# Rounding of the last block's weights: the magic addition moved from GpSimd to VectorE, and VectorE's steps reordered

## The diff under test

The block maximum is taken of the raw values' magnitudes instead of the masked exponents, and the maximum (128x16) is masked afterwards. A piece's work on VectorE is cut in two, `block_limits` and `scaled`, with the clips of the piece before between them. The addition of the magic number goes from GpSimd to VectorE, and GpSimd keeps the subtraction alone. Semaphore counts follow. `mx_magic` stays for the activations.

```diff
     def loaded(self, sp, p):
...
-            sp.wait_ge(self.s_sub, 2 * (p - MX_RING + 1))
+            sp.wait_ge(self.s_sub, p - MX_RING + 1)
...
+    def block_limits(self, dve, p):
+
+        nc, at = self.chip.nc, 8 * p
+        _, r, c = self.piece(p)
+        am, mlow, lim, nlim = self.limits(p)
+        dve.wait_ge(self.s_wl[p % MX_RING], self.landed_before[p % MX_RING] + 16 * (p // MX_RING + 1))
+        nc.vector.tensor_reduce(am, by_block(self.raw[p % MX_RING][0:r, 0:c]), AX.X, ALU.max, apply_absolute_value=True)\
+            .then_inc(self.s_sc, 1)
+        dve.wait_ge(self.s_sc, at + 1)
+        nc.vector.tensor_scalar(am.bitcast(U32), am.bitcast(U32), EXPO, None, ALU.bitwise_and).then_inc(self.s_sc, 1)
+        dve.wait_ge(self.s_sc, at + 2)
+        nc.vector.tensor_scalar(mlow, am, 0.25 * 1.5 * 2.0 ** 22, None, ALU.mult).then_inc(self.s_sc, 1)
+        nc.vector.tensor_scalar(lim, am, 1.5, None, ALU.mult).then_inc(self.s_sc, 1)
+        nc.vector.tensor_scalar(nlim, am, -1.5, None, ALU.mult).then_inc(self.s_sc, 1)
+
     def scaled(self, dve, p):
-        _, r, c = self.piece(p)
-        dve.wait_ge(self.s_wl[p % MX_RING], self.landed_before[p % MX_RING] + 16 * (p // MX_RING + 1))
-        if p >= 2:
-            dve.wait_ge(self.s_sub, 2 * (p - 1))
-        mx_magic(self.chip.nc, dve, self.s_sc, 6 * p, self.raw[p % MX_RING][0:r, 0:c], self.ex[p % 2][0:r, 0:c],
-                 *self.limits(p), 1)
-
-    def rounded(self, pool, p):
-        nc = self.chip.nc
+
+        nc, at = self.chip.nc, 8 * p
         _, r, c = self.piece(p)
         src, ex = self.raw[p % MX_RING][0:r, 0:c], self.ex[p % 2][0:r, 0:c]
-        pool.wait_ge(self.s_sc, 6 * p + 6)
-        nc.gpsimd.tensor_tensor(src, src, ex, ALU.add).then_inc(self.s_sub, 1)
-        pool.wait_ge(self.s_sub, 2 * p + 1)
+        if p >= 2:
+            dve.wait_ge(self.s_sub, p - 1)
+        nc.vector.tensor_scalar(ex.bitcast(U32), src.bitcast(U32), EXPO, None, ALU.bitwise_and).then_inc(self.s_sc, 1)
+        dve.wait_ge(self.s_sc, at + 6)
+        nc.vector.scalar_tensor_tensor(out=by_element(ex), in0=by_element(ex), scalar=1.5 * 2.0 ** 22,
+                                       in1=per_element(self.limits(p)[1]), op0=ALU.mult, op1=ALU.max).then_inc(self.s_sc, 1)
+        dve.wait_ge(self.s_sc, at + 7)
+        nc.vector.tensor_tensor(src, src, ex, ALU.add).then_inc(self.s_sc, 1)
+
+    def rounded(self, pool, p):
+
+        _, r, c = self.piece(p)
+        pool.wait_ge(self.s_sc, 8 * p + 8)
         if p >= MX_OUT_RING:
             pool.wait_ge(self.s_t, p - MX_OUT_RING + 1)
-        nc.gpsimd.tensor_tensor(self.out[p % MX_OUT_RING][0:r, 0:c], src, ex, ALU.subtract).then_inc(self.s_sub, 1)
+        self.chip.nc.gpsimd.tensor_tensor(self.out[p % MX_OUT_RING][0:r, 0:c], self.raw[p % MX_RING][0:r, 0:c],
+                                          self.ex[p % 2][0:r, 0:c], ALU.subtract).then_inc(self.s_sub, 1)
...
     def steps(self, dve, pieces):
 
         for p in pieces:
-            self.scaled(dve, p)
+            self.block_limits(dve, p)
             if p:
                 self.clipped(dve, p - 1)
+            self.scaled(dve, p)
```

More of the change, by code:

```diff
@@ L1167, in __init__ @@
         self.s_sc = sem("mxw_scale_step")
-        self.s_sub = sem("mxw_round_step")
+        self.s_sub = sem("mxw_rounded")
         self.s_clip = sem("mxw_clip_step")
@@ L1212, in clipped @@
     def clipped(self, dve, p):
         _, r, c = self.piece(p)
-        dve.wait_ge(self.s_sub, 2 * p + 2)
-        dve.wait_ge(self.s_sc, 6 * p + 6)
+        dve.wait_ge(self.s_sub, p + 1)
+        dve.wait_ge(self.s_sc, 8 * p + 8)
         mx_clipped(self.chip.nc, dve, self.s_clip, 2 * p, self.out[p % MX_OUT_RING][0:r, 0:c], *self.limits(p)[2:])
```

## The program it belongs to

```python
def _quant_elem(x, mbits):
    emin = 0.0
    max_norm = (2.0 - 2.0 ** (-mbits)) * 2.0 ** EMAX
    ax = jnp.abs(x)
    e = jnp.floor(jnp.log2(jnp.maximum(ax, 2.0 ** (-30))))
    e = jnp.maximum(e, emin)
    step = jnp.exp2(e - mbits)
    q = jnp.round(x / step) * step
    return jnp.clip(q, -max_norm, max_norm)

def _mx_quant(x, mbits):                       # blocks of 32
    s = x.shape
    xb = x.reshape(s[:-1] + (s[-1] // BLOCK, BLOCK))
    amax = jnp.max(jnp.abs(xb), axis=-1, keepdims=True)
    shared_exp = jnp.floor(jnp.log2(jnp.where(amax > 0, amax, 1.0))) - EMAX
    scale = jnp.exp2(shared_exp)
    q = _quant_elem(xb / scale, mbits) * scale
    return q.reshape(s)
...
x = x + jnp.tanh(g_ffn[3]) * _L3_ffn_ref(_layernorm(x, axis=-1), L3_ffn_w_gate, L3_ffn_w_up, L3_ffn_w_down)
```

## Where the time went without the edit

| | before |
|---|---|
| median of 3 runs | 454.33 us |
| profiled execution, span of its slowest core | 459.3 us |
| spans of the eight cores in it | 448.4 to 459.3 us |
| VectorE busy (655 instructions) | 399.5 us, 87% |
| TensorE busy (2821) | 382.7 us, 83% |
| ScalarE busy (656) | 205.5 us, 45% |
| GpSimd busy (110) | 109.4 us, 24% |
| GpSimd's additions, L1206 x34 | 45.3 us |
| GpSimd's subtractions, L1210 x34 | 43.7 us |

### Its profile

The page is one execution under the profiler, slowest core; times in us unless marked ns, Lnnn a source line. Parts: engine busy times, 40 slices in busy tenths (PEclk is TensorE's granted clock), DMA queues, the critical chain, the costliest instruction groups (busy, mean ns, idle before and its releaser), DMA issues.

```text
span 459.3 us, 7551 instructions; the slowest of 8 cores (448.4 to 459.3 us)
## 1 busy us (share of the span) xinstructions
PE 382.7 (83%) x2821; PEld 247.8 (54%) x2821; DVE 399.5 (87%) x655; ACT 205.5 (45%) x656; POOL 109.4 (24%) x110
## 2 busy tenths in 40 slices
PE   3689889798898999998887792849966998958997
PEld 3435435355564566656675492723423768626865
DVE  4699989999997899898388999999999779998592
ACT  3266785979998998941210121204401111220210
POOL 2500000100000000004224544435525336243040
PEclk9757999989998999999798997959998788876888
DMA  5600932022102100205433762243111104100000
GB/s 114 231 17 13 311 108 71 0 70 69 37 34 69 44 15 1 69 1 206 133 166 121 208 210 60 80 151 131 41 39 46 46 2 100 33 16 1 1 1 23
DMA packets 15814, 35.51 MB, mean 77 GB/s; under 512 B 3105, under 2 KB 5025, under 8 KB 14882
## 3 DMA queue, kind: packets, MB, share of 16 engines
q1 hardware_dynamic: 15634, 31.89, 22.4%
q10 hardware_dynamic: 144, 3.15, 1.9%
HBM read 33.65 MB, written 0.26 MB: 74 GB/s over the span
## 4 chain that ended last, share of the span: by engine, by line
PE 40%; DVE 33%; ACT 12%; issue 10%; DMA 2%; POOL 2%; SPq 1%; DVEq 0%; ACTq 0%; POOLq 0%
PE bank L353 16%; PE bank L209 8%; DVE region_nf L1097 6%; DVE region_nf L1095 6%; ACT region_nf L394 5%; DVE region_nf L1103 4%; DVE region_nf L1110 4%; ACT region_nf L305 3%; PE bank L443 3%; DVE region_nf L341 2%; DMA region_scratch<-in_mask 2%; PE bank L494 2%; PE bank L418 1%; DVE region_scratch L1454 1%; ACT region_nf L487 1%
## 5 line engine op out<-in xcount | busy, mean ns | idle before, releaser
L341 DVE TENSOR_SCALAR region_nf<-region_nf 128x1536 f16<-128x1536 f32 x157 | 138.8, 952 | 7.3 <-ACT region_nf L305 5.8
L353 PE MATMUL bank<-region_nf 128*128 128x512 f16 x495 | 128.4, 400 | 9.2 <-ACT region_nf L394 6.6
L1206 POOL TENSOR_TENSOR region_nf<-region_nf 128x512 f32<-128x512 f32 (+2 forms) x34 | 45.3, 1332 | 226.6 <-DVE region_nf L1103 226.6
L353 PEld LDWEIGHTS bank<-region_nf 128*128 128x128 f16 x495 | 47.5, 101 | 65.9 <-issue 13.7
L209 PE MATMUL bank<-ones,ident 128*128 128x128 bf16 x962 | 74.0, 246 | 1.9 <-POOL nf_shift L260 1.9
L209 PEld LDWEIGHTS bank<-ones,ident 128*128 128x128 bf16 x962 | 69.2, 113 | 7.1 <-issue 2.9
L305 ACT ACTIVATE region_nf<-region_nf,nf_rec 128x64 f32<-128x64 f32 x240 | 60.8, 405 | 7.6 <-DVE nf_rec L292 7.6
L1110 DVE TENSOR_TENSOR region_nf<-region_nf 128x512 bf16<-128x512 bf16 (+2 forms) x68 | 58.1, 854 | 2.0 <-POOL region_nf L1210 0.8
L394 ACT ACTIVATE region_nf<-bank,nf_absmax_scaled 128x64 f32<-128x64 f32 x238 | 49.6, 392 | 12.2 <-PE bank L353 7.7
L1210 POOL TENSOR_TENSOR region_nf<-region_nf 128x512 bf16<-128x512 f32 (+2 forms) x34 | 43.7, 1285 | 2.7
L1255 ACT COPY region_nf<-bank 128x512 bf16<-128x512 bf16 (+1 forms) x22 | 12.7, 575 | 59.1 <-PE bank L1244 59.1
(11 more groups left out here) (273 smaller groups left out, 513.7 us busy)
## 6 DMA issues: line engine op xcount, KB each, us to landing
region_nf<-in_l_w SPq DMA_DIRECT2D x30, 256.0 KB, 3.7
region_nf<-in_l_wq ACTq DMA_DIRECT2D x1, 3072.0 KB, 11.8
region_nf<-in_l_wo SPq DMA_DIRECT2D x4, 768.0 KB, 5.2
region_nf<-in_l_w_gate SPq DMA_DIRECT2D x10, 256.0 KB, 2.7
region_nf<-in_l_w_up SPq DMA_DIRECT2D x10, 256.0 KB, 2.9
region_nf<-in_l_w_down SPq DMA_DIRECT2D x8, 256.0 KB, 2.9
region_l<-in_l_worg SPq DMA_DIRECT2D x1, 1024.0 KB, 9.7
region_l<-in_l_down SPq DMA_DIRECT2D x1, 1024.0 KB, 12.6
```

Of the source, the lines that this page charges most:

```text
L341: self.chip.nc.vector.tensor_scalar(side, self.raw[c % RAW_RING], BOUNDS[i], step, ALU.is_le if i < ZERO else ALU.is_gt, ALU.mult).then_in ...
L353: mm = self.chip.nc.tensor.matmul(self.chip.bank(5 + j), self.fold[:, i, :], self.sides[at % SIDE_RING][:, j * D:(j + 1) * D], start=(i == ...
L1206: nc.gpsimd.tensor_tensor(src, src, ex, ALU.add).then_inc(self.s_sub, 1)
```

## Measured

Faster: a run takes 4.3% less time than it did.

The kernel with the change takes 434.67 us (median of 4 runs, 432.47 to 436.68) against 454.31 us before (4 runs, 452.95 to 454.79). The ratio is 0.9568, with a 95% interval of 0.9533 to 0.9604: 19.6 us faster. The forecast was 446 us, 440 to 452.5: the direction held, the size did not.

What follows compares the result with a forecast made beforehand. VectorE was taken to bound the kernel from about 235 us on. Direct periods gain 10.5 us, casts lose 2, the last clip gives under 1, TensorE takes back perhaps a fifth: net about 8 us, 446 us predicted, range 440 to 452.5.

Steps and rivals of the forecast that it cites:

- VectorE bounds the part with the rounding, through what GpSimd holds up: From about 235 us on, VectorE busy 19.59 of 20 us; exclusion with GpSimd's add and subtract sets the 5.16 us piece period.
- The maximum hides beside GpSimd's subtraction, the small mask behind it is held: In each piece, the 1.02 us maximum was expected hidden under the subtraction; small mask and scalings were taken to be held.
- A direct period (one piece straight behind another) of 4.4 us instead of 5.16, 15 of them, 10.5 us in all: Some 15 of 34 pieces followed directly by another: new period 4.4 us, 0.7 less each, 10.5 us gained.
- A cast behind a piece still waits for the subtraction and turns the period from 5.48 to 5.9 us, a loss of 2 us: Five pieces followed by a cast: cast held, maximum no longer hidden, period 5.48 to about 5.9 us, 2 us lost in all.
- Behind other operations little changes: Pieces followed by sums, reciprocal or PSUM reads: little change claimed, no size given.
- TensorE takes back a fifth, since it fills its time with dummy products: Outside the clip wait at 351.01, TensorE fills its time with dummy products and takes back perhaps a fifth of the gain.
- the about 9.5 us that the forecast had before TensorE's fifth: Over the pieces: 10.5 us from direct periods, 2 us lost at casts, under 1 us from the last piece's clip.
- The strongest way to the other side, a held maximum and 461 us: If the subtraction holds the strided maximum: direct period 5.4 to 5.5 us, kernel near 461 us; slower by over 0.5%: chance 0.07.

## Looking back

### Why the prediction was right in direction and too small

The main cause of the 19.6 us (454.31 to 434.67 us, ratio 0.9568) is the order on VectorE: an operation that GpSimd does not hold up, the 1.02 us block maximum, now stands beside GpSimd's rounding, and those that it does hold up, the clips, the large exponent mask and the casts, stand elsewhere. With the order changed alone, both GpSimd operations kept, the kernel took 437.1 us, a ratio of 0.9635 (0.9558 to 0.9712): about five sixths of the gain. With the addition moved alone the ratio was 0.9951. With everything changed but the clips put ahead of the maximum again it was 1.0111. And with GpSimd out of the rounding altogether the new order was no gain but a loss, 454.2 us against 449.4 us for the old one, so the order pays only through what runs beside GpSimd. Of the 22.5 us by which the steps from piece to piece became shorter, 4.8 came with a higher granted clock of TensorE and not from VectorE's own periods (below); how the change brings that about was not tested.

The Trainium skill ("SBUF — State Buffer", "Who interferes with whom") says that VectorE and GpSimd share one pair of ports, which the first to issue keeps for its whole instruction; that `tensor_scalar`, copies and casts in the modes that use it, and operations with two SBUF inputs, contend with a GpSimd operation that reads SBUF; and that `tensor_reduce` does not on this chip. The traces agree: the cast took 0.42 us ahead of a subtraction and 1.38 us when issued under one, and the maximum 1.01 us under it and 1.00 us in the open.

Point by point:

- **VectorE bounds the part with the rounding, through what GpSimd holds up: right.** Before, the second clip took 1.37 us and the mask 1.49 us per piece, where 0.4 is undisturbed. After, the 68 clips fell from 58.1 to 28.1 us.
- **The maximum hides beside GpSimd's subtraction, the small mask behind it is held: right.** 1.01 us beside the subtraction, and 0.41 us for the small mask against 0.17.
- **A direct period (one piece straight behind another) of 4.4 us instead of 5.16, 15 of them, 10.5 us in all: right, slightly small.** It is 4.30 to 4.34 us. Eleven full ones give 9.3 us and four with narrower pieces 2.7, together 12.0 us.
- **A cast behind a piece still waits for the subtraction and turns the period from 5.48 to 5.9 us, a loss of 2 us: wrong, and the step that failed.** The cast is the first operation behind the addition. It is issued 0.16 us before GpSimd starts, takes 0.42 us instead of 1.48, and leaves the maximum to hide beside the subtraction. The five periods gave 5.3 us instead of costing 2, a difference of 7.3 us. With a 0.41 us sum put ahead of each cast they took 1.38 us and the kernel 440.2 us. The sign could have been read before: there too the first clip started 0.16 us ahead of GpSimd's addition, and the pair took 1.82 us, 1.37 of them the second clip, so that the first had not been held. What is held is decided by which operation is issued first, and the cast's place in that race was what the change altered. The pair in the timeline of before, ahead of GpSimd's addition at 349.30:

```profile
349.14 1.82 DVE L1110 TENSOR_TENSOR region_nf<-region_nf 96x512 bf16<-96x512 bf16 x2
```

- **Behind other operations little changes: right for VectorE's own work.** Ten such periods changed by 0.8 us more to 0.5 us less each, together 0.4 us less; behind the long reciprocal it was 0.02.
- **TensorE takes back a fifth, since it fills its time with dummy products: wrong, it gave 4.8 us on top.** The 33 steps from piece to piece are 22.5 us shorter: 12.0 direct, 5.3 with casts, 0.4 as said, and 4.8 in three steps in which VectorE waits for TensorE. These are the one over the second attention (19.76 to 16.94 us), the one behind the third feed-forward's gate work (7.07 to 6.00) and the one behind the fourth attention's score maxima (10.88 to 9.96). Cores of the kernel before that kept a granted clock of 1.00 needed no more than the changed kernel: 16.95 us on two cores in the first step, 9.85 on two in the third, and in the second 5.93 on the one core that had 1.00 in the 6 us ahead of it, where the others had 0.63 to 0.72 (and the changed kernel 0.75 to 0.84). So what was saved there goes with the clock. In the second attention 50 dummy products took 4.98 us before, on a core whose granted clock was 0.70 there (the 1.2 GHz level for part of the time), and 2.96 us after at 1.00; before, five of eight cores were at 0.70 to 0.77 in this stretch, after, none. The higher clock is not that of one execution alone: the mean over the eight cores was 0.949 to 0.954 in each of the four runs of the changed kernel, and at most 0.938 in each of the 31 runs of the kernel before beside the experiments. Why it rose was not tested. With the addition alone moved, four of eight cores still fell to 0.75 to 0.77 in the second attention.
- **The kernel's time.** The median core's last residual update comes 22.8 us earlier, but the time is that of the slowest core, which gained 19.6; what the spread of the cores takes there was not followed. Against the about 9.5 us that the forecast had before TensorE's fifth, the 22.5 us have 7.3 more from the casts, 1.5 from the direct periods, and most of the rest from the steps with the higher clock. The casts are the largest single miss.
- **The strongest way to the other side, a held maximum and 461 us**, did not occur.

What moving the addition to VectorE is worth follows from the same runs: a direct period gains 0.38 us by it on top of the order (4.70 to 4.32), but where two maxima follow a cast it loses 0.55 (5.05 to 5.60) and behind the reciprocal 0.73, since there GpSimd's time was hidden and VectorE's is not. In all it brings the ratio from 0.9635 to 0.9568, and the intervals of the two overlap, so that its own share, about 3 us, is not settled; the sum over the periods, 2.8 us, agrees with it.

### What to carry to other kernels

Where VectorE and GpSimd work by turns on one tile, write down for each VectorE operation whether the trace shows it held beside GpSimd, and put those that are not (here the block maximum, 1.01 us, and a residual update that reads PSUM, 0.74 us) where GpSimd runs and the rest where it does not; the same operations in the wrong order cost 24 us here (458.8 against 434.7). An operation issued directly behind the one that releases GpSimd still got in first here, by 0.16 us, so cost each one by its place in that race and not by its kind. Moving work from GpSimd to VectorE paid only where GpSimd's time was exposed. And compare the steps in which TensorE is waited for at equal granted clock before counting them to the change.

### What the runs showed of the hardware

- A VectorE operation that follows the releasing one directly started 0.16 us before GpSimd's (274.11 and 274.27 us in the changed kernel), and where it was a cast, GpSimd was the one held: its subtraction showed 1.38 us behind a cast of 0.42 us, 1.65 us behind a cast of 0.68 us, and 1.27 us undisturbed.
- A small operation is held as well as a large one: a scaling of 128x16 elements took 1.26 us under a GpSimd operation, 0.17 us otherwise (seen with the order alone changed).
- Held time counts as busy: the clips' 58.1 us before were 28.1 us of work. In the run with the clips first the same wait showed as 1.38 us idle, since there a semaphore and not the hold kept them back.
